# A joint state product: all eight batches pass the mamba layer of a two-layer decoder ahead of attention

**Profiler page.** One profiled execution on the slowest core, in us unless ns is written; L12 is line 12 of the kernel. 1 busy time (PEld: TensorE's weight loads), 2 busy tenths in 40 slices (PEclk: granted clock), 3 DMA queues, 4 the chain that ended last, 5 costly groups with the idle time before them and its releaser, 6 DMA issues.

```text
span 707.8 us, 14140 instructions
## 1 busy us (share of the span) xinstructions
PE 611.2 (86%) x5369; PEld 415.8 (59%) x5416; DVE 536.3 (76%) x1489; ACT 443.2 (63%) x883; POOL 172.6 (24%) x336
## 2 busy tenths in 40 slices
PE   0878688998999999988887869998989998999686
PEld 0255454765846768745566535686755586866354
DVE  8767788689688677977758686968898848887732
ACT  1423447788686778866454456777877877667432
POOL 9442333040112012203333321501251001122101
PEclk9999899999999999999999999999999999999958
DMA  8220000000000000002403020000000000000001
GB/s 291 73 71 1 2 2 1 1 3 1 1 2 1 2 2 2 2 17 90 113 9 98 24 91 1 1 2 1 2 3 1 2 3 1 2 2 2 2 1 30
DMA packets 17876, 16.94 MB, mean 24 GB/s; under 512 B 4208, under 2 KB 17040, under 8 KB 17552
## 3 DMA queue, kind: packets, MB, share of 16 engines
q10 hardware_dynamic: 7056, 8.98, 4.0%
q1 hardware_dynamic: 10752, 7.05, 3.4%
HBM read 14.69 MB, written 1.07 MB: 22 GB/s over the span
## 4 chain that ended last, share of the span: by engine, by line
PE 61%; DVE 22%; ACT 9%; issue 3%; POOL 2%; DMA 1%; ACTq 0%; another core or an unknown queue 0%; POOLq 0%; SPq 0%; DVEq 0%
PE psB L1635 10%; PE psA L1648 9%; PE psO L1583 7%; PE psB L1559 6%; DVE negmax L1226 6%; PE psA L1540 5%; ACT P L914 4%; PE psM L1437 3%; PE psM L1519 2%; DVE negmax L1223 2%; PE psM L1391 2%; PE psO L1574 2%; PE psM L1593 2%; PE psA L1535 1%; DVE QT L1214 1%
## 5 line engine op out<-in xcount | busy, mean ns | idle before, releaser
L914 ACT ACTIVATE P<-psB 128x512 f32<-128x512 f32 x320 | 178.1, 597 | 61.9 <-PE psB L1559 39.7
L1226 DVE TENSOR_REDUCE negmax<-psA 128x2 bf16<-128x512 f32 x256 | 165.3, 687 | 29.5 <-PE psA L1540 14.4
L1559 PE MATMUL psB<-QT,kz_s 128*128 128x256 bf16 x512 | 91.4, 274 | 8.3 <-ACT P L914 4.3
L1540 PE MATMUL psA<-kz_s,QT 128*128 128x512 bf16 x209 | 77.9, 392 | 13.8 <-DVE negmax L1226 7.2
L921 ACT ACTIVATE P<-psB,W 128x256 f32<-128x256 f32 x160 | 66.6, 472 | 29.1 <-PE psB L1635 23.9
L1583 PE MATMUL psO<-P,vp 128*32 128x256 f32 x1024 | 68.5, 385 | 2.3 <-ACT P L914 2.2
L1648 PE MATMUL psA<-w,P 128*128 128x128 f32 x512 | 66.7, 277 | 0.1
L1559 PEld LDWEIGHTS psB<-QT,kz_s 128*128 128x128 bf16 x512 | 40.4, 98 | 44.8 <-ACT P L914 21.6
L1635 PE MATMUL psB<-xnT,w 128*128 128x256 f32 x256 | 65.9, 386 | 0.4 <-ACT P L914 0.2
L721 POOL TENSOR_SCALAR veps<-mv 128x2 f32<-128x2 f32 x40 | 9.8, 244 | 222.6 <-DVE mv L1027 221.9
L1648 PEld LDWEIGHTS psA<-w,P 128*128 128x128 f32 x512 | 61.9, 192 | 1.6 <-DVE negmax L1226 0.2
(11 more groups left out here) (192 smaller groups left out, 1175.6 us busy)
## 6 DMA issues: line engine op xcount, KB each, us to landing
P<-decay_rows ACTq DMA_DIRECT2D x8, 512.0 KB, 4.9
w<-expert_w ACTq DMA_DIRECT2D x2, 1024.0 KB, 10.5
QT<-decay_rows ACTq DMA_DIRECT2D x4, 512.0 KB, 6.1
x<-x SPq DMA_DIRECT2D x8, 128.0 KB, 3.4
P<-decay_rows SPq DMA_DIRECT2D x2, 512.0 KB, 4.5
QT<-spare SPq DMA_DIRECT2D x64, 4.0 KB
y<-base SPq DMA_DIRECT2D x8, 128.0 KB, 1.9
W<-weights SPq DMA_DIRECT2D x1, 940.0 KB, 8.5
```

The source lines that it names most:

```text
L914: act.activation(P[:, p, :, :].rearrange("p a s -> p (a s)"), psB[:, s.u % B_BANKS, :], ACT.Exp, scale=LAYERS[s.L]["scale"]).then_inc(b_dr ...
L1226: dve.tensor_reduce(maxima(s), ps.rearrange("p (h c) -> p h c", h=2), AX.X, ALU.max, negate=True).then_inc(a_drained, 1)
L1540: ins = pe.matmul(ps, QT[j][:, h // L["HB"], t * 128:t * 128 + 128], keys_of(s)[:, kv:kv + 2, :].rearrange("p h s -> p (h s)"), start=True ...
L1559: ins = pe.matmul(ps[:, i * S:i * S + S], keys_of(s)[:, kv + i, kc * 128:kc * 128 + 128], QT[j][:, h // L["HB"], :], start=True, stop=True)
```

**Timings so far.**

| | before |
| --- | --- |
| median of 3 runs | 704.59 us (704.17 to 709.97; the three are 709.97, 704.59 and 704.17) |
| span of the profiled execution | 707.8 us (its own time is not listed apart from the three) |
| PE matmuls busy | 611.2 us, 86% of the span |
| PE weight loads busy | 415.8 us, 59% |
| DVE busy | 536.3 us, 76% |
| ACT busy | 443.2 us, 63% |
| POOL busy | 172.6 us, 24% |
| chain that ended last, by engine | PE 61%, DVE 22%, ACT 9%, issue 3%, POOL 2%, DMA 1% |
| HBM read and written | 14.69 MB and 1.07 MB |

**Reference program.**

```python
xn = (x - mu) / jnp.sqrt(var + 1e-05) * ln_g + ln_b          # x is itself a layernorm
x_proj, z = jnp.split(xn @ W_in.T + b_in, 2, axis=-1)
z = jax.nn.silu(z)
dt = jnp.clip(jnp.exp(log_dt), 0.0001, 1.0)
A_bar = jnp.clip(jnp.exp(-jnp.exp(A_log) * dt[:, None]), 1e-08, 1.0 - 1e-08)
B_proj = x_proj @ W_B.T * dt.mean()                           # (8, 256, 16)
A_mean = jnp.exp(t_idx[:, None, None] * jnp.log(A_bar)[None]).mean(axis=1)   # (256, 16)
x_mean = causal_convolution(B_proj, A_mean)                   # each state with its own decay row
y = (x_mean @ W_C.T + D_skip * x_proj) * z
x = x + (y @ W_out.T + b_out + residual)
...
x = x + cross_attention(layernorm(x), context)                # 16 heads, 64 context positions
x = x + expert_layer(layernorm(x))                            # attention, top 2 of 8 experts
x = x + self_attention(layernorm(x))
x = x + cross_attention(layernorm(x), context)
x = x + mlp(layernorm(x))
```

**Modification.** All eight batches run T1 to T3 in the prologue. Their state inputs go into separate columns of the same weight blocks, so that one T4 gives the states of all eight; T5 takes each batch's rows of that one product, through a weight matrix `wc` of its own that is zero elsewhere. T5 and T6 of all eight follow. The steps D and the tile `toep` are gone: the decay matrices are loaded once, into P buffers 0 to 7. Batches 4 to 7 keep their mamba tiles in the key tiles `kz` of the self-attention layers until T6; a new step Z on GpSimd then blanks these tiles and the value tiles, which before were blanked at the start (by DVE and by GpSimd). `x` and the layernorm tiles exist once per batch. The decay rows are averaged in four column groups into 32 rows each and leave in two copies and two stores; the identity copy and the centring matrix come after the decay rates on DVE. Weights of later layers are loaded behind the decay matrices, on SP's queue. The drain counts of the PSUM banks of A and B are kept per bank. The orders of all engines are new.

```diff
 def stream(b):
-    out = [Step("D", "m", b)] if b >= SLOTS else []
-    out += [Step("T1", "m", b, q) for q in range(2)] + [Step(k, "m", b) for k in ("T2", "T3", "T4", "T5", "T6")]
+    out = [Step("T1", "m", b, q) for q in range(2)] + [Step("T2", "m", b), Step("T3", "m", b)]
+    if b == 0:
+        out.append(Step("T4", "m", b))
+    out += [Step("T5", "m", b), Step("T6", "m", b)]
+    if b >= SLOTS:
+        out.append(Step("Z", "m", b))
 ORDER = {
     "PE": (
-        "0w0101ww00x0012011020002a012a0a21aa123aaa1011010b00311bba00002bb00002000b30a0bw000baaa0a02axa0a32a22131ac1aa11"
...
+        "01021032143254365476757600102132345456w677ww00x0001a00aa01aaaa1011010b010abb1b00000b0200000200abbw0b002a0aa00"
...
     "DVE": (
-        "01201w203ww30x00100100002a10102a12211011100b01010000b00002003000020w200x022213c11133221111111c111101111100110a"
...
+        "2134510025634607127345760102132345456w7607ww020x000a03100a111011100b001100000000b00200200020w00x12221c11121121"
...
+        m_xn2 = [v[:, :, :] for v in on] + [halves(v[0]) for v in late]
+        m_zt = [v[:, :, :].rearrange("p t d -> p (t d)") for v in on] + [v[0] for v in late]
...
+        def state_columns(b):
+            v = bdiag[:, :, b:b + 1]
+            return bass.AP(v.tensor, v.offset, [v.ap[0], [NS * 32, T], [4 * 34, 4], [32, 4]])
-        blocks = [*spread, *kz["s0"], *kz["s1"]]
+        blocks = [*spread, *kblk["x0"], *kblk["x1"]]
 # SP
-            sp.wait_ge(decay_row, NS // 2)
-            sp.dma_start(decay[:, 0:S].unsqueeze(0), P[0:1, 0:NS // 2, :, :].rearrange("p a b s -> p (a b) s")).then_inc(decay_stored, 16)
-            sp.wait_ge(decay_stored, 32)
+            for k in range(2):
+                sp.wait_ge(decay_row, k + 1)
+                sp.dma_start(decay[8 * k:8 * k + 8, 0:S].rearrange("(c a) s -> c a s", a=2),
+                             decay_src[0:128:32, k, :].rearrange("c (a s) -> c a s", a=2)).then_inc(decay_stored, 16)
+            sp.wait_ge(decay_stored, 48)
             for n in range(NS // 4):
-                sp.dma_start(decay_home(SLOTS - 1, n), decay_part(n)).then_inc(first_loaded[n], 16)
+                sp.dma_start(decay_home(n), decay_part(n)).then_inc(first_loaded[n], 16)
+            sp.dma_start(w1[:, :], w1_in).then_inc(weights2_loaded, 16)
...
 # POOL
+                if s.kind == "Z":
+                    drained(previous(s, "T6", "m"))
+                    mark(pool.memset(vp[j][:, :], 0.0))
+                    if j == 0:
+                        mark(pool.memset(kn[:, :, :].rearrange("p h w -> p (h w)").bitcast(F32), 0.0))
...
+                    for t in ([kz["s0"][j]] if j < K_SETS else kz["s1"]):
+                        mark(pool.memset(t[:, :, :].rearrange("p h s -> p (h s)").bitcast(F32), 0.0))
...
 # ACT
-                if s.kind == "D":
-                    y = find(batches[s.b - SLOTS], "H", "f")
-                    if ahead(a_drained, y.a + 1):
-                        act.wait_ge(a_drained, y.a + 1)
-                    for n in range(RESIDENT):
-                        act.dma_start(decay_home(j, n), decay_part(n)).then_inc(decay_loaded[j], 16)
 # DVE
-            blank(blocks[:6])
+            blank(blocks)
             if ahead(early_loaded, 32):
                 dve.wait_ge(early_loaded, 32)
-            dve.tensor_copy(identb[:, :], wc_("ident")).then_inc(ident_ready, 1)
-            dve.tensor_tensor(centre[:, :], wc_("ident"), wc_("ones"), ALU.subtract).then_inc(centre_ready, 1)
...
             dve.tensor_copy(dt[:, 2:3], psM[:, 0, 0:1]).then_inc(dt_mean, 1)
-            blank(blocks[6:])
+            dve.tensor_copy(identb[:, :], wc_("ident")).then_inc(ident_ready, 1)
+            dve.tensor_tensor(centre, wc_("ident"), wc_("ones"), ALU.subtract).then_inc(centre_ready, 1)
...
-                    dve.tensor_scalar(bdiag[:, :, 0:NS * 33:33], psM[:, m, 0:T * NS].rearrange("p (t s) -> p t s", t=T),
+                    dve.tensor_scalar(state_columns(s.b), psM[:, m, 0:T * NS].rearrange("p (t n c) -> p t n c", t=T, c=4),
                                       dt[:, 2:3], None, ALU.mult).then_inc(misc_drained[m], 1)
 # PE
-                pe.matmul(psB[0:1, n % 2, :], wc_("ones")[:, 0:1], P[:, 8 + n, :, :].rearrange("p a s -> p (a s)"),
-                          start=True, stop=True).then_inc(decay_mean, 1)
+                c = n % 4
+                pe.matmul(psB[32 * c:32 * c + 32, n // 4, :], wc_("ones")[:, 0:32], P[:, 8 + n, :, :].rearrange("p a s -> p (a s)"),
+                          start=True, stop=True, skip_group_check=True).then_inc(decay_mean, 1)
...
                 if s.kind == "T4":
-                    drained(previous(s, "T3", "m"))
-                    m = take(s)
-                    if s.b >= SLOTS:
-                        if ahead(decay_loaded[j], 16 * RESIDENT * (s.b // SLOTS)):
-                            pe.wait_ge(decay_loaded[j], 16 * RESIDENT * (s.b // SLOTS))
+                    for y in order["PE"]:
+                        if y.kind == "T3":
+                            drained(y)
+                    m = take(s)
...
                 if s.kind == "T5":
-                    drained(previous(s, "T4", "m"))
-                    m = take(s)
-                    pe.matmul(psM[:, m, 0:S], wc[:, :], xm[j][:, :], start=True, stop=True).then_inc(misc_filled[m], 1)
+                    drained(find(batches[0], "T4", "m"))
+                    m = take(s)
+                    pe.matmul(psM[:, m, 0:S], wc[:, s.b, :], xm, start=True, stop=True).then_inc(misc_filled[m], 1)
```

More of the change, by code:

```diff
@@ L249, in marks @@
             out["base_ready"] = 1
+        if s.kind == "Z":
+            out["late_blank"] = 1
     if engine == "ACT":
@@ L297, in number @@
     place = {y: n for n, y in enumerate(order["PE"])}
-    assert all(place[find(batches[b], "T4", "m")] < place[find(batches[SLOTS - 1], "Q", "x0")] for b in range(SLOTS))
+    assert all(place[find(batches[b], "T5", "m")] < place[find(batches[j], "Q", "x0")] for b in range(B) for j in (SLOTS - 2, SLOTS - 1))
+    assert all(place[find(batches[0], "T4", "m")] < place[y] for y in order["PE"] if y.kind in ("S", "G"))
     keys = [y for y in order["PE"] if y.kind == "K" and y.L == "s0"]
@@ L346, in decoder @@
         b2 = sb("b2", [128, D])
-        wc = sb("wc", [128, D])
-        rows = sb("rows", [128, R_N])
+        wc = sb("wc", [128, B, D])
+        rows = sb("rows", [128, R_N - R_AT["bout"][0]])
         rope = sb("rope", [128, T_N])
         identb = sb("identb", [128, 128], BF16)
-        centre = sb("centre", [128, 128])
         minus_half = sb("minus_half", [128, T])
@@ L356, in decoder, with each @@
         dt = sb("dt", [128, 4])
-        toep = sb("toep", [128, NS - 4 * RESIDENT, S])
-        x = both("x", [128, T, D])
+        def each(name, shape, dt=F32):
+            return [sb(f"{name}{b}", shape, dt) for b in range(B)]
+        x = each("x", [128, T, D])
         base = both("base", [128, T, D])
         xnT = both("xnT", [128, S])
[L363 to L368, removed]
+        stats = each("stats", [128, T, 6])
+        mv = each("mv", [128, T, 2])
+        veps2 = each("veps2", [128, T])
+        rstd2 = each("rstd2", [128, T])
+        veps = each("veps", [128, T])
+        rstd = each("rstd", [128, T])
         xpT = both("xpT", [128, S])
         zs = both("zs", [128, S])
-        bdiag = sb("bdiag", [128, T, NS * 32 + 32])
-        xm = xnT
+        bdiag = sb("bdiag", [128, T, NS * 32])
         spare = both("spare", [128, 2, S])
@@ L397, in decoder @@
         xn2 = on
-        zt = [on[j][:, :, :].rearrange("p t d -> p (t d)") for j in range(SLOTS)]
         onT = xpT
-        mlaT = xm
+        mlaT = xnT
         lg = both("lg", [128, T, E])
@@ L412, in decoder, with halves @@
         yout = base
+        late = [k[:, :, :].rearrange("p h s -> p (h s)").bitcast(F32).rearrange("p (n s) -> p n s", s=S) for k in (*kz["s0"], *kz["s1"])]
+        late = [[late[n][:, i, :] for i in range(8)] for n in range(K_SETS)] + [[late[K_SETS + i // 2][:, i % 2, :] for i in range(8)]]
+        def halves(v):
+            return v.rearrange("p (t c) -> p t c", t=T)
+        m_xn2 = [v[:, :, :] for v in on] + [halves(v[0]) for v in late]
+        m_zt = [v[:, :, :].rearrange("p t d -> p (t d)") for v in on] + [v[0] for v in late]
+        m_xnT = [v[:, :] for v in xnT] + [v[1] for v in late]
+        m_xpT = [v[:, :] for v in xpT] + [v[2] for v in late]
+        m_zs = [v[:, :] for v in zs] + [v[3] for v in late]
+        m_y1 = y1 + [v[4] for v in late]
+        m_y2 = y2 + [v[5] for v in late]
+        m_xn = [v[:, :, :] for v in qf] + [halves(v[6]) for v in late]
+        m_base = [v[:, :, :] for v in base] + [halves(v[7]) for v in late]
+        iota = queries[SLOTS - 1][:, 0, :]
+        centre = queries[SLOTS - 1][:, 1, 0:128]
+        xm = queries[SLOTS - 1][:, 2, :]
+        decay_src = queries[SLOTS - 2][:, :, :].rearrange("p (k a) s -> p k (a s)", k=2)
+        rates = [v[:, 0:NS] for v in xnT]
```

(96 more changed lines are left out.)

248 lines of the change are left out of this document (119 added, 129 removed).

**Forecast.** It took the kernel to be bound by TensorE's instruction stream in the middle and start-up latency in front. Terms: 13 + 12 + 5 + 5 - 8 = 27 us gained, 678 us; range 660 to 696.

**After the run.** Run time went up by 2.8%.

| | before | after |
| --- | --- | --- |
| median | 706.69 us (4 runs, 704.17 to 709.97) | 725.51 us (4 runs, 723.82 to 726.85) |
| ratio to before, 95% interval | | 1.0276 [1.0237, 1.0315] |
| profiled execution: time, span | time not listed, span 707.8 us | 725.04 us, span 723.2 us |
| mean granted TensorE clock in the span | 0.971 | 0.922 |

What follows compares the result with a forecast made beforehand.

Steps and rivals of the forecast that it cites:

- Late state products: Stretch from 350 to 450 us: four late state products leave the chain of waits, worth 11 to 15 us.
- the other late mamba work: Late batches' projections, transposes, state columns and state output move to the front: 3 us a batch, 12 us for four.
- a fuller seam: 350 to 450 us: recovers 5 of the 11 us by which TensorE is less busy than in the steady stretch.
- Moved into a stretch where TensorE has room: Front of the kernel: the late batches' other mamba work, 12 us, goes where TensorE was said to have room.
- first scores 8 us later: Start of attention, before at 54.14 us: four more batches on VectorE, 3 to 4 us each, against sooner decay rows.
- At full clock: Late batches' mamba work moved to the front: input projection priced at 1.06 us, output projection at 0.45 us.
- Decay rows sooner: Start of the kernel: VectorE's identity copy, holding the decay rows up by 5.61 us, moves behind them with seven blanking passes.
- Two early products, 5 us: Beside the first attention steps: the two or so early state products that run there give back another 5 us.
- The late blanking on GpSimd mostly hides: Ahead of the first expert-layer keys, which wait for GpSimd's late blanking: it should mostly hide; no size given.
- The stated way to lose: Eight-batch prologue as serial chain, VectorE and GpSimd slowing each other: scores over 35 us later, 713 us; slower by over 1%: 0.06.

**Why the prediction was wrong.**

The main cause: with one joint product the first score matmul of attention has to wait for the mamba layer of all batches, and that prologue is a chain of waits from engine to engine. First scores come 29.1 us later (54.1 to 83.2 us), where 8 had been counted. From there to the end only 13.7 us come back (653.7 to 640.0 us), where 35 had been counted.

About half of the net loss of 19 us is the moved work itself: the mamba layer of batches 4 to 7 was taken from a place where most of its time was hidden and put into one where all of it is on the path. Leaving it out of the kernel before gave back 12 us (705.7 to 693.7 us); leaving it out of the kernel after gave back 22 us (725.5 to 703.6 us), 20.7 of them ahead of the first score matmul (83.2 to 62.5 us). The other half, 9.9 us, is there without this work; it too arises ahead of the first scores, and its cause is only in part known (see the end of this section).

Point by point:

- *Late state products, 11 to 15 us, and the other late mamba work, 12 us, all gained; 5 us more from a fuller seam.* This is the first step that failed: about 30 us were counted for the stretch from 350 to 450 us. Without any late mamba work the kernel before is 12 us faster (10 to 17 by the interval), 10.3 us of it behind the first scores in the profiled executions. The state products did stand in the chain of waits with 2.74 to 3.87 us each, but a length in that chain was taken for a gain. After the change matmuls are busy 77.2 us of that stretch where they had been 83.7, and the granted clock is 0.88 where it had been 0.95. The kernel before without the late mamba work shows the same, 78.6 us at 0.90, so it is the missing work and not the new order that leaves the seam emptier, and not shorter by as much. That the other waits there (layernorms on GpSimd, scores on VectorE, new batches starting) take the place of a product that goes is the likely reason; no run takes it apart.
- *Moved into a stretch where TensorE has room; first scores 8 us later, from 3 to 4 us of VectorE for each of four more batches, less what sooner decay rows save.* This is the second failure, as large: 29.1 us. The four batches cost 20.7 us there, 5.2 each: 14.4 us up to the joint product (its start at 36.4 us without them, at 50.8 with them) and 6.3 from there to the first scores. The other 8.4 us are there without them (62.5 against 54.1 us), where a saving had been set. Room on an engine was taken for room on the path. In the prologue one batch's layernorm transpose and input projection go back and forth between TensorE and ScalarE over two PSUM banks, 3.7 us a batch, and eight batches take from 21 to 50 us; VectorE, whose time had been counted, is busy 0.83 us from 40 to 50 us.
- *At full clock.* The input projection was priced at 1.06 us from a stretch at full clock. In the prologue of the kernel after it takes 1.7 to 2.1 us, at a granted clock of 0.51 from 20 to 47.6 us, half of full speed (1.2 of 2.4 GHz). Before it fell, at 20.2 us, TensorE had finished the decay averages in four column groups by 14.4 us and the short centring products by 17.0 us, and was waiting 4.4 us for the first layernorm; in the kernel before, the averages ran from 17.5 to 27.4 us and the clock stood at 1.00 from 17.5 to 46.6 us. With filler matmuls in the waits ahead of the first scores the clock was 0.94 from 20 to 47.6 us, a batch took 2.60 us in place of 3.7, and the kernel took 715.6 us in place of 725.5, 11 us by the ratios to the runs beside them. The Trainium skill, "TensorE: Matmul & The Clock Gate", section "What's actually happening", says that the throttled clock is the default and that activity releases it. By that rule, filling the waits should raise the clock, and the trace agrees. The default at a start is not seen here: the granted clock is given as 1.00 in the first 17.5 us of the kernel before, in which TensorE was busy 0.56 us.
- *Decay rows sooner.* Right, and worth nothing here. The decay matrices had landed by 26 us (issued by 18.4 us, at most 7.5 us to land), the product began at 50.8 us, held up by the state columns of the last batches. In the kernel before it began at 38.0 us. The 5.61 us of VectorE's identity copy, which were to be saved, were no fixed cost either: the same copy took 0.86 us in the kernel before without late mamba work, with the same blanking on GpSimd beside it.
- *Two early products, 5 us.* Not seen: the first expert matmul is 27.3 us late and the first MLP matmul 29.2, after first scores 29.1 us late.
- *The late blanking on GpSimd mostly hides.* Right for this order: it stands in the chain nowhere up to 110 us. That hangs on its place, as the kernel with the old orders showed: in one piece ahead of attention's first layernorm it stood in the chain with 12.7 us, and the kernel took 739.5 us.
- *The stated way to lose (first scores over 35 us later, 713 us at the end)* named the right place, at a chance of 0.06 and with the wrong engines: the passage runs between TensorE and ScalarE. 29 us were enough, since so little was won back behind, and the end came at 725 us.

What is not settled: without any late mamba work the kernel after is still 9.9 us slower than the kernel before (703.6 and 693.7 us), with first scores 13.8 us later (62.5 and 48.7 us). Of these, 11 us lie between the first state product and the first scores (26.1 us in place of 15.1), where the chain has the output projections of four batches and then 8.6 us of context steps; in the kernel before the context steps ran beside the first product. Its clock is at half for long stretches of the prologue as well. Filler matmuls there gave no difference in the median (705.0 us), but took 8.9 us of the chain themselves. So hand-overs, order and clock were not told apart for this part, and the change's other parts (loads, places of blanking, drain counts) were not taken back one by one. The two prices also overlap: the 22 us of the late work in front were measured at the half clock that the fillers raise. The new orders behind the first scores are not the cause: with the old orders there, the kernel took 642.0 us from first scores to the end, beside 640.0.

**What to carry to other kernels.**

Work on a chain of waits is worth its length only if nothing else is ready to take its place there; leaving it out of the kernel prices it in one run, at its old place and at its new one. An engine's idle time in a prologue is no room if the idle time is the wait of a hand-over: ask what the passage of one item from engine to engine costs, and multiply. Batching a small product over all items makes it wait for the last item, so it pays only if the items would have been finished by then anyway.

**What the runs showed of the hardware.**

- TensorE can be busy by its records and still at half clock: 21.84 us of 27.6 in the prologue at a granted clock of 0.51, beside 22.01 us at 0.94 with filler matmuls in the waits. The busy share didn't show the loss; the mean duration of one projection did.
- Useless matmuls in the waits ahead of the first scores made the kernel some 11 us faster (ratio to before 1.0124 in place of 1.0276).
- The clock also goes with the spread of one kernel's runs: 10 runs of the kernel after with fillers and without late mamba work lay between 696.6 us (mean clock 0.956) and 705.8 us (0.937 to 0.939).
- One and the same copy on VectorE (128x128 float32 to bf16) took 5.70 us in the profiled execution of the kernel before and 0.86 us in that of the kernel before without the late mamba work, at the same place of the program and with the same memsets on GpSimd beside it (from 9.5 us to 13.7 and to 13.9 us). A wait read from one profile can be off by that much.
